# A graph layer on one core: residuals written into PSUM ahead of the products, powers taken together, node relu on ScalarE, normalising on VectorE

### Which function is being tuned?

```python
h = relu(layernorm_plain(x))
xn = layernorm(h, g1, b1)
msg = relu(xn[src] + edge_attr)
aggr = segment_sum(msg, dst, num_segments=50000)
u = (1.0 + eps_gin) * xn + aggr
x1 = h + relu(u @ Wg1 + bg1) @ Wg2 + bg2
f = gelu(layernorm(x1, g2, b2) @ Wf1 + bf1, exact) @ Wf2 + bf2
out = x + x1 + f
```

### What was edited?

- The two bias products leave TensorE. ScalarE writes the scaled residual `n_h` into the bank `p_gout` (four 128x128 pieces), VectorE writes x + x1 into the bank `p_out`; the products add to them, and VectorE adds the bias rows when it reads the banks.
- The centred relu of the node rows goes from VectorE to ScalarE. The second normalising of node and edge rows goes from ScalarE to VectorE, in two scalar_tensor_tensor passes of four pieces each, which take over the product with g1 and the following sum.
- The powers of two node stages, and in every second step that of the edge chunk, become one GpSimd instruction of 12 or 16 columns.
- The transposes of `p_z2` stand ahead of the product into `p_gout`. Buffer rings are deeper (8 and 4 instead of 6 and 3).
- The preparation of parameters moves behind the first merge, without the splitting of the bias; two products write the banks once in full before the pipeline. The table is set to zero in halves of the former parts, spread over more steps.

```diff
@@ -15,7 +15,7 @@
 J = 4
 PAIR = 2
 BLOCK = P * J
-NODE_TURN = 6
+NODE_TURN = 8
...
+            def zero_halves_begun(t):
+
+                return 4 if t < 0 else min(2 * len(ZERO_PARTS), 6 + t)
+
+            def set_to_zero(halves):
+
+                for half in halves:
+                    part, second = half // 2, half % 2
                     lo, hi = ZERO_PARTS[part]
+                    lo, hi = (lo, (lo + hi) // 2) if second else ((lo + hi) // 2, hi)
                     a = (hi - lo) * D // P // ZERO_W
                     sp.dma_start(aggr[lo:hi, :].rearrange("(p a r) d -> p a (r d)", p=P, a=a),
                                  zeros[:].unsqueeze(1).to_broadcast([P, a, ZERO_W])).then_inc(s_zeroed[part], 16)
...
+            def power(r, s, lo, hi):
+
+                return nc.gpsimd.tensor_tensor(n_rstd[0:r, s, lo:hi], n_var[0:r, s, lo:hi],
+                                               minus_half[0:r, 0:(hi - lo) * J].rearrange("p (a j) -> p a j", j=J),
+                                               ALU.pow)
...
-                            pool.wait_ge(q, 16)
+                            pool.wait_ge(q, 32)
                     if not apart:
                         for q in s_zeroed[zeroed_for(c.k - 1) if c.k else 0:zeroed_for(c.k)]:
-                            pool.wait_ge(q, 16)
...
             def step(node, edge, halves, apart):
-                if (b := node(1)) is not None:
-                    r, s = b.rows, b.slot(6)
+                b, ending = node(1), node(4)
+                together = b is not None and ending is not None and b.rows == ending.rows
+                if b is not None:
                     pool.wait_ge(s_nvar, b.at + 1)
-                    nc.gpsimd.tensor_tensor(n_rstd[0:r, s], n_var[0:r, s],
-                                            minus_half[0:r].rearrange("p (a j) -> p a j", j=J),
-                                            ALU.pow).then_inc(s_nrstd, 1)
+                    if together:
+                        pool.wait_ge(s_var2, ending.at + 1)
+                    c = edge(2) if 0 in halves else None
+                    with_chunk = c is not None and joined(c, apart)
+                    if with_chunk:
+                        assert together and block_beside(c) == b.k
+                        pool.wait_ge(s_evar, c.at + 1)
+                    power(b.rows, b.slot(8), 0, 4 if with_chunk else 3 if together else 2).then_inc(s_nrstd, 1)
+                if ending is not None and not together:
+                    pool.wait_ge(s_var2, ending.at + 1)
+                    power(ending.rows, after_three(ending), 2, 3).then_inc(s_rstd2, 1)
                 if 1 in halves and not 0 in halves:
                     merged_first(edge, apart)
-                if (b := node(4)) is not None:
-                    r, s = b.rows, b.slot(6)
-                    pool.wait_ge(s_var2, b.at + 1)
-                    nc.gpsimd.tensor_tensor(n_rstd2[0:r, s], n_var2[0:r, s], minus_half[0:r, 0:J],
-                                            ALU.pow).then_inc(s_rstd2, 1)
...
-                if 0 in halves and (c := edge(2)) is not None:
+                if 0 in halves and (c := edge(2)) is not None and not joined(c, apart):
                     r, s = c.rows, c.slot(3)
...
+            def seed_gout(b, js):
+                r = b.rows
+                for j in js:
+                    last = nc.scalar.activation(p_gout[0:r, j, :], n_relu[0:r, b.slot(4), j, :],
+                                                ACT.Identity, scale=n_rstd[0:r, b.slot(8), 0, j:j + 1])
+                if js[-1] == J - 1:
+                    last.then_inc(s_nh, 1)
...
             def step(node, edge, halves, apart):
 
-                for k in range(max(KF, J)):
-                    if k < KF and (b := node(6)) is not None:
-                        gelu(b, k)
-                    if k < J and (b := node(2)) is not None:
-                        if k == 0:
-                            act.wait_ge(s_nrstd, b.at + 1)
-                            reached(act, s_x2, b.at - 5)
-                        r = b.rows
-                        last = nc.scalar.activation(n_h[0:r, b.slot(6), k, :], n_relu[0:r, b.slot(3), k, :],
-                                                    ACT.Identity, scale=n_rstd[0:r, b.slot(6), 0, k:k + 1])
-                        if k == J - 1:
-                            last.then_inc(s_nh, 1)
-                    if k == 0 and 1 in halves and 0 not in halves:
-                        merged_rows(edge(3))
-                    if k == 1 and (b := node(3)) is not None:
-                        hidden(b)
+                if (b := node(6)) is not None:
+                    gelu(b, 0)
+                if (b := node(3)) is not None:
+                    act.wait_ge(s_nrstd, b.at + 1)
+                    reached(act, s_x2, b.at)
+                    if b.is_number(0):
+                        act.wait_ge(s_seeded, 2)
+                    seed_gout(b, (0, 1))
+                if 1 in halves and 0 not in halves:
+                    merged_rows(edge(3))
+                if (b := node(6)) is not None:
+                    gelu(b, 1)
+                if (b := node(3)) is not None:
+                    hidden(b)
+                    seed_gout(b, (2, 3))
+                if (b := node(0)) is not None:
+                    r = b.rows
+                    act.wait_ge(s_nminus, b.at + 1)
+                    reached(act, s_nzg, b.at - 3)
+                    for j in range(J):
+                        last = nc.scalar.activation(n_relu[0:r, b.slot(4), j, :], n_x[0:r, b.slot(8), j, :], ACT.Relu,
+                                                    bias=n_minus[0:r, b.slot(8), j:j + 1])
+                    last.then_inc(s_nrelu, 1)
+                if (b := node(6)) is not None:
+                    gelu(b, 2)
+                    gelu(b, 3)
                 if 0 in halves and (c := edge(3)) is not None:
...
-                if 1 in halves and (c := edge(2)) is not None:
-                    act.wait_ge(s_eshift, c.at + 1)
-                    reached(act, s_ezg, c.at - 2)
-                    per_row(e_z[:, c.slot(3)], e_relu[:, c.slot(3)], e_rstd[:, c.slot(3)],
-                            e_shift[:, c.slot(3)], c.rows).then_inc(s_ez, 1)
-                if (b := node(1)) is not None:
-                    act.wait_ge(s_nshift, b.at + 1)
-                    reached(act, s_nzg, b.at - 1)
-                    per_row(n_z[:, b.slot(2)], n_relu[:, b.slot(3)], n_rstd[:, b.slot(6), 1],
-                            n_shift[:, b.slot(6)], b.rows).then_inc(s_nz, 1)
                 if (b := node(4)) is not None:
                     r = b.rows
-                    act.wait_ge(s_rstd2, b.at + 1)
+                    if b.fixed and b.k >= NB - 4:
+                        act.wait_ge(s_rstd2, b.k - (NB - 5))
+                    else:
+                        act.wait_ge(s_nrstd, b.at + 4)
                     reached(act, s_tz2, b.at - 1)
                     for j in range(J):
-                        last = nc.scalar.activation(n_z2[0:r, b.slot(2), j, :], n_x2[0:r, b.slot(3), j, :],
-                                                    ACT.Identity, scale=n_rstd2[0:r, b.slot(6), j:j + 1])
+                        last = nc.scalar.activation(n_z2[0:r, b.slot(2), j, :], n_x2[0:r, b.slot(4), j, :],
+                                                    ACT.Identity, scale=n_rstd[0:r, after_three(b), 2, j:j + 1])
...
                 nc.vector.tensor_scalar(g1e_row[:], g1_row, eps_col[:, 0:1], float(D) ** 0.5, ALU.mult,
                                         ALU.mult).then_inc(s_scaled_params, 1)
 
-                nc.vector.tensor_copy(bias_part[:, 0], bias_row).then_inc(s_part, 1)
-                dve.wait_ge(s_part, 1)
-                nc.vector.tensor_tensor(bias_rest[:], bias_row, bias_part[:, 0], ALU.subtract).then_inc(s_part, 1)
-                dve.wait_ge(s_part, 2)
-                nc.vector.tensor_copy(bias_part[:, 1], bias_rest[:]).then_inc(s_part, 1)
-                dve.wait_ge(s_part, 3)
-                nc.vector.tensor_tensor(bias_row, bias_rest[:], bias_part[:, 1], ALU.subtract).then_inc(s_part, 1)
-                dve.wait_ge(s_part, 4)
-                nc.vector.tensor_copy(bias_part[:, 2], bias_row).then_inc(s_part, 1)
-                dve.wait_ge(s_part, 5)
-                dve.wait_ge(s_rows, 1)
-                for i in range(3):
-                    for j in range(J):
-                        last = nc.vector.tensor_copy(bias_rows[32 * i:32 * i + 1, :, j, :],
-                                                     bias_part[32 * i:32 * i + 1, i])
-                last.then_inc(s_rows, 1)
                 dve.wait_ge(s_wf1, 1)
                 dve.wait_ge(s_wf1_mean, 1)
                 nc.vector.tensor_tensor(wf1g[:], wf1g[:], p_f[1][:].rearrange("p j q -> p (j q)"),
@@ -663,24 +673,11 @@
                                               of[0:rows, j:j + 2, :].rearrange("p j d -> p d j"))
...
```

(216 more changed lines are left out.)

58 lines of the change are left out of this document (17 added, 41 removed).

### Where does the old version spend its time?

How to read it: one execution, slowest core, us unless ns; L and a number is a source line. 1 busy time by engine, 2 the same in 40 slices (tenths; PEclk the granted TensorE clock), 3 DMA queues, 4 the chain that set the end, 5 groups by cost and what they waited for, 6 DMA issues and landing times. The chain is left out here.

```text
span 1097.5 us, 22877 instructions
## 1 busy us (share of the span) xinstructions
PE 1016.6 (93%) x6778; PEld 877.5 (80%) x6876; DVE 939.4 (86%) x3077; ACT 958.8 (87%) x2354; POOL 909.4 (83%) x649
## 2 busy tenths in 40 slices
PE   2247999999999999999999999999999999999998
PEld 1135888888888888888888888888888888878887
DVE  6568979999999989989989989989989989988642
ACT  1357989999999999999999999999999999989773
POOL 5679888899999899999899999989999999876720
PEclk9657999999999999999999999999999999999999
DMA  7777789655555555555554554554555554433211
GB/s 232 214 208 209 225 299 321 165 142 133 118 140 131 126 135 131 128 134 131 133 134 120 135 140 114 138 138 111 143 135 112 142 134 120 127 79 90 57 55 39
DMA packets 110163, 156.87 MB, mean 143 GB/s; under 512 B 24531, under 2 KB 50303, under 8 KB 110030
## 3 DMA queue, kind: packets, MB, share of 16 engines
q1 hardware_dynamic: 70054, 128.99, 37.9%
q0 software_dynamic: 37760, 25.66, 16.4%
q10 hardware_dynamic: 2216, 0.66, 0.3%
HBM read 90.61 MB, written 64.61 MB: 141 GB/s over the span
## 5 line engine op out<-in xcount | busy, mean ns | idle before, releaser
L433 POOL DMA_INDIRECT aggr_sums<-e_merged,e_index x196 | 331.3, 1690 | 68.2 <-issue 42.3
L934 PEld LDWEIGHTS p_out<-wf,n_act 128*128 128x128 f32 x3136 | 365.5, 192 | 3.6
L934 PE MATMUL p_out<-wf,n_act 128*128 128x128 f32 x3136 | 365.9, 275 | 0.1
L503 ACT ACTIVATE n_act<-p_f,bf1e_col 128x512 f32<-128x512 f32 x392 | 268.8, 686 | 47.7 <-PE p_f L890 47.5
L422 POOL DMA_INDIRECT e_x<-in_x,e_cols x196 | 231.3, 1180 | 50.1 <-issue 48.3
L890 PE MATMUL p_f<-n_z2T_high,wf_low 128*128 128x512 f32 x392 | 202.1, 515 | 7.8 <-ACT n_act L503 7.0
L494 ACT ACTIVATE n_z<-n_relu,n_shift,n_rstd 128x128 f32<-128x128 f32 x392 | 161.3, 485 | 26.9 <-DVE n_shift L682 26.9
L461 POOL TENSOR_TENSOR n_rstd<-n_var,minus_half 128x8 f32<-128x8 f32 x98 | 174.5, 1780 | 5.9 <-DVE n_var L703 3.6
L469 POOL TENSOR_TENSOR n_rstd<-n_var,minus_half 128x4 f32<-128x4 f32 x98 | 144.9, 1479 | 35.1 <-DVE n_var L835 35.0
L531 ACT ACTIVATE n_h<-n_relu,n_rstd 128x128 f32<-128x128 f32 x392 | 158.3, 406 | 0.0
L890 PE MATMUL p_f<-n_z2T_low,wf_high 128*128 128x512 f32 x392 | 155.2, 396 | 0.0
(11 more groups left out here) (95 smaller groups left out, 1742.5 us busy)
## 6 DMA issues: line engine op xcount, KB each, us to landing
n_x<-in_x SPq DMA_DIRECT2D x97, 256.0 KB, 2.7
n_aggr<-aggr_sums SPq DMA_DIRECT2D x97, 256.0 KB
out_dram<-n_out SPq DMA_DIRECT2D x97, 256.0 KB, 4.4
aggr_sums<-zeros SPq DMA_DIRECT2D x13, 1024.0 KB, 6.2
e_dst<-in_dst_rows SPq DMA_DIRECT2D x49, 256.0 KB, 4.2
e_attr<-in_attr SPq DMA_DIRECT2D x48, 256.0 KB, 3.2
aggr_sums<-zeros SPq DMA_DIRECT2D x6, 2048.0 KB, 9.0
e_x<-in_x,e_cols POOLq DMA_INDIRECT x196
```

The source lines that it names most:

```text
L433: nc.gpsimd.indirect_dma_start(out=aggr, out_offset=bass.IndirectOffsetOnAxis(ap=e_index[0:r, s, j:j + 1], axis=0), in_=e_merged[0:r, s, j ...
L503: nc.scalar.activation(n_act[:, k, :, 0:b.rows], p_f[k % 2][:, :, 0:b.rows], ACT.Gelu, bias=bf1e_col[:, k:k + 1]).then_inc(s_act, 1)
L934: last = nc.tensor.matmul(p_out[0:b.rows, j, :], n_act[:, k, j, 0:b.rows], wf2[:, k, :], start=False, stop=(k == KF - 1), skip_group_check ...
```

### What were the times without the change?

| what | value |
|---|---|
| time, median of 3 | 1099.48 us (1099.12 to 1101.86) |
| profiled execution | 1099.35 us, span 1097.5 us |
| PE busy | 1016.6 us (93%) |
| VectorE (DVE) busy | 939.4 us (86%) |
| ScalarE (ACT) busy | 958.8 us (87%) |
| GpSimd (POOL) busy | 909.4 us (83%) |

### What happened to the run time?

The kernel now needs 2.5% less time.

The changed kernel takes 1073.3 us (1073.02 to 1073.76), the kernel before 1100.28 us in the same comparison: a ratio of 0.9746, 95% interval 0.9727 to 0.9766. That is some 27 us gained. It lies in the stated range of 1036 to 1079 us, but 17 us above the 1056 us given as the likeliest case.

The account below looks back on a forecast made before the run. The prediction took TensorE to set the pace before and after the change: 43 us from the bias products plus 3 us at the start, less some 3 us for new waits, gave 1056 us, range 1036 to 1079 us.

Parts of the forecast that it names:

- the bias products cost it 0.22 us each: TensorE, every round: each of the two bias products delays the next product by 0.22 us; 98 x 0.44 = 43 us gained.
- VectorE's wait for ScalarE's edge rows: VectorE, once in two rounds: its 1.25 us wait for the edge rows that ScalarE normalises would go away.
- VectorE would stay level or get 0.2 us lighter per round: VectorE, every round: relu and 512-column passes leave, four-piece normalising passes priced at 0.79 us come; level or 0.2 us less.
- TensorE's round would be 9.75 us: Long middle: without the bias products TensorE keeps the pace, at about 9.75 us a round instead of some 10.2.
- The strongest counter-case: VectorE's in-order queue waits for ScalarE's relu, 0.6 us a round: about 1115 us; chance of any slower result 0.05.
- the 3 us put down for such waits: Whole kernel: some 3 us lost to new waits between ScalarE's relu and VectorE's statistics.
- 3 us at the start: Kernel start: bias splitting and parameters leave the third chunk's way and zeroing is spread; only 3 us, being partly transfer-bound.
- The forecast of 43 us: Whole kernel, net gain: about 46 us together, less some 3 us for new waits, giving 1056 us.

### Why was the prediction right in direction and off in size?

**What happened.** The kernel before was paced by TensorE, at 10.18 us a round, while VectorE was idle for 49.1 of the 660 us from 220 to 880 us. Without the two bias products TensorE can go at 9.66 us when nothing else is in the way, and with their 0.44 us that makes 10.10 of the 10.18 us. The 9.66 us showed in a test kernel (1042.1 us) whose VectorE passes leave out the product with g1 and the sums, and whose ScalarE copies the merged edge rows later; its result is not the layer's. The changed kernel went at 10.01 us, because VectorE became the pace: its gaps came to 8.3 us in 660, two of its rounds took 20.00 us, and putting 0.79 us of relu work back on it raised the round to 10.74 us and the time to 1131.2 us (one execution). This new limit, not TensorE, decided how much of the freed time came out: 0.17 us a round.

**Right: TensorE paced the kernel before and the bias products cost it 0.22 us each.** In the last rounds, without edges, a round fell by 0.39 us (9.05 to 8.66) of the 0.44 forecast. Putting the two products back on the changed kernel raised its time to 1100.2 us, level with the kernel before.

**Right: VectorE's wait for ScalarE's edge rows goes away.** It was 41.2 us in the stage from 220 to 880 us, and is gone, as VectorE now normalises these rows itself.

**Wrong: VectorE would stay level or get 0.2 us lighter per round.** This is the step that failed, by its price for the normalising passes. The prediction took 0.79 us for four 128-column pieces, read from the relu, which is a tensor_scalar with one tensor to read. The new passes are scalar_tensor_tensor, with two, and take 1.05 us. There are three such passes a round on average (two for the node, two for the chunk in every second round): 3 x 0.26 = 0.78 us. The forecast of 0.2 us less becomes about 0.58 us more. The trace has 0.63 us more, 10.01 us against 9.38. The 9.38 us come from these rows of VectorE in the kernel before:

```profile
599.52 0.69 DVE L837 TENSOR_TENSOR n_x2b<-n_x 128x512 f32<-128x512 f32 x1
...
612.25 0.15 DVE L682 SCALAR_TENSOR_TENSOR n_shift<-n_stat,n_rstd 128x4 f32<-128x4 f32 x1
612.58 0.69 DVE L689 TENSOR_TENSOR n_z2T_low<-p_z,n_z2T_high 128x512 fp32r<-128x512 f32 x1 [0.18 <-ACT n_z2T_high L547]
613.19 0.15 DVE L703 SCALAR_TENSOR_TENSOR n_var<-n_var,n_stat 128x4 f32<-128x4 f32 x1
...
619.88 0.69 DVE L837 TENSOR_TENSOR n_x2b<-n_x 128x512 f32<-128x512 f32 x1
```

Two rounds took 20.36 us (599.52 to 619.88). The two waits put the next start off by 0.33 us (612.25) and 1.41 us (613.19 to 614.60), where such a small operation costs 0.07, so 18.76 us of work are left for two rounds. The prediction also put a second term at nothing: the read of `p_out`, which the write of x + x1 into the same bank must wait for, now costs 0.79 us from start to start (603.55 to 604.34) instead of 0.60, some 0.18 us a round; smaller differences make up for most of it. With the normalising passes reading one tensor, a pass cost 0.79 us and the kernel 1062.4 us.

The warning was in the profile before. A 512-column tensor_scalar at the start took 0.48 us, a 512-column tensor_tensor 0.68 us (609.12):

```profile
16.22 0.48 DVE L624 TENSOR_SCALAR wf1g<-wf,g_col 128x512 f32<-128x512 f32 x1
```

The Trainium skill, "VectorE: DVE Perf Modes", section "The perf-mode tier table (the rule you actually need)", lists float32 tensor_scalar in SBUF at 2x and tensor_tensor at 1x; the trace agrees in direction, with 0.48 against 0.68 us for 512 columns. scalar_tensor_tensor reads two tensors as well, and it too was the slower here, 1.05 against 0.79 us for four pieces.

**Wrong: TensorE's round would be 9.75 us.** Even with VectorE relieved it was 9.91 us, as a new wait of TensorE was put at nothing. In rounds with a merge, ScalarE writes two of the four residual pieces into `p_gout` and copies the merged edge rows ahead of the second gelu, which empties the bank for TensorE's fourth group of `p_f` products. That group came 0.57 us after the product ahead (608.08 to 608.65) instead of 0.23, and the round with a merge took 10.82 us. Moving the copy behind the last two residual pieces brought it to 10.32 us, the mean round to 9.66 us and that kernel from 1062.4 to 1042.1 us; in the changed kernel, held by VectorE, the same move left the time where it was (1071.2 us, intervals overlap).

**The strongest counter-case did not come.** It was that VectorE's queue would wait for ScalarE's relu at 0.6 us a round; its 1115 us are 98 x 0.6 us on top of the forecast of 1056 us. From 220 to 880 us VectorE has no gap ahead of its statistics of the relu, so the 3 us put down for such waits did not come either. VectorE did become the limit, by its own work.

**Wrong: 3 us at the start, for the moved parameters and the spread zeroing together.** Up to block 16 the change gained 11.0 us, and none of it was left with the zeroing of the table in whole parts: block 0 began at 108.7 us (before 107.6, changed 104.2), the first 16 rounds took 168.0 us again (before 168.1, changed 160.5), and the time was 1085.1 us. The moved parameters stayed in that run, so no gain of their own shows. In four profiled runs with the same preparation block 0 began between 102.7 and 106.3 us, so single microseconds there say little. No run took the parameters, the deeper rings or the moved transposes back alone.

The forecast of 43 us was 43 on TensorE and 3 at the start, less 3 for new waits. What came was 11.0 us up to block 16, 10.9 in the long middle and 4.3 behind it. That the time lies in the stated range, up to 1079 us, is partly luck: without the spread zeroing, whose worth was misjudged, it was 1085.1 us.

### What carries over to other kernels?

When work is moved off the pacing engine, price the engine that takes it with rows of the same instruction form: the same number of tensors read, not only the same number of columns. Then write down the round of every engine with its waits, not only that of the pacing one; here two limits lay 0.1 us apart, and relieving VectorE alone, or moving ScalarE's copy alone, gave about a third or less of what both gave (11 and 2 us against 31). Where several engines stand close, a test that loads or relieves one engine at a time tells the limits apart better than busy shares: TensorE showed 99% busy in the kernel that VectorE held.

### What did the runs show of the hardware that was not expected?

- On VectorE, four 128-column float32 pieces took 1.05 us as scalar_tensor_tensor, with two tensors read, and 0.79 us as tensor_scalar, with one.
- GpSimd's powers grow with the columns: the joined ones take 2.31 us for 12 columns and 2.93 us for 16, against 1.74 us for 8 and 1.49 us for 4 in the kernel before. With 1.63 us for the chunk's own, that is 8.1 us in two rounds before and 5.2 after; no run tested what it is worth.
- Spreading the zeroing over more rounds, with the same bytes, was worth 12 us in the changed kernel: with the DMA engines at 0.70 instead of 0.90 from 110 to 195 us the compute rounds ran at 10.05 instead of 10.77 us.
